# Perceiver's first attention: key splits turned by a transposing transfer, values in other groups

## The diff under test

The split keys of a batch are turned by one transfer with `transpose=True` into `k_turned`, from which two plain transfers fill `k_one` and `k_both`; `turn_keys` on TensorE and `turned_copy` on ScalarE are gone. The transfer for batch b+2 is issued in batch b, after its key split, and SyncE's other transfers are put in a new order around it. The unit tables are new: later value groups, earlier key splits, other places for the maxima, sums, queries and output. One of the normalised row buffers `y` is dropped to make room, so the prologue turns its rows in another order.

```diff
-TURN_U = (0, 3)
-VALUES_U = ({10: (0, 1, 2, 3), 13: (4,), 23: (5,), 24: (6, 7, 8), 25: (9, 10, 11)},
-            {9: (0,), 12: (1,), 17: (2, 3), 20: (4, 5), 22: (6,), 24: (7, 8), 25: (9, 10, 11)})
+VALUES_U = ({12: (0, 1, 2), 17: (3, 4, 5), 21: (6, 7), 25: (8, 9, 10, 11)},
+            {8: (0,), 12: (1,), 15: (2,), 16: (3, 4, 5, 6, 7), 25: (8, 9, 10, 11)})
 LAST_VALUES_U = 1
 LAST_VALUES = ((12,), (12,))
-HOLD_U = (5, 7)
-SUMS_U = (7, 14)
-MAX_U = ((6, 9, 11, 15, 17, 19, 21, 24), (5, 8, 10, 13, 15, 19, 21, 23))
-INVERT_STEP = (2, 5)
+HOLD_U = (8, 6)
+SUMS_U = (8, 4)
+MAX_U = ((3, 7, 10, 14, 17, 19, 21, 22), (3, 5, 8, 10, 13, 16, 17, 21))
+INVERT_STEP = (2, 6)
 NORM_STEP = (3, 7)
-PRODUCT_STEP = (6, 8)
-QUERY_STEP = (4, 5)
-OUT_STEP = 7
-ROPE_K, KEY_LOW_K = (5, 4), (12, 7)
-KEY_HIGH_U = (21, 15)
-QUERY_U = (15, 18)
-OUT_U = 21
+PRODUCT_STEP = (4, 8)
+QUERY_STEP = (5, 6)
+OUT_STEP = 8
+ROPE_K, KEY_LOW_K = (1, 1), (3, 6)
+KEY_HIGH_U = (12, 10)
+QUERY_U = (16, 19)
+OUT_U = 23
 SHIFT_U = 24
...
+        k_turned = sb("k_turned", [P, KT, P], F16)
...
+            def turn_keys(n):
+                sp.dma_start(k_turned[:, :, :], k_split[:, :, :, :].rearrange("p t a d -> p (t a d)"), transpose=True).then_inc(keys_turned, 16)
+
+            def place_keys(n, j):
+                turned = k_turned[:, :, :].rearrange("p t k -> p (t k)")
+                if isinstance(n, int) and n < 2:
+                    sp.wait_ge(keys_turned, 16 * (n + 1))
+                else:
+                    sp.wait_ge(score_ready, UNITS * (n - 1))
+                sp.dma_start(k_one[j][0:DC, :], turned[DC:P, 0:L]).then_inc(keys_placed, 16)
+                sp.dma_start(k_both[j][:, :], turned[:, 0:L]).then_inc(keys_placed, 16)
...
             def step(i):
                 for j in range(2):
                     b = 2 * i + j
                     if exists(b + 1):
-                        for piece in range(2):
-                            place_key_highs(b + 1, 1 - j, piece)
+                        if not (isinstance(b, int) and b == 0):
+                            place_keys(b + 1, 1 - j)
+                        sp.wait_ge(score_ready, UNITS * b + 1)
+                        place_queries(b + 1, 1 - j)
+                        if not (isinstance(b, int) and b == 0):
+                            sp.wait_ge(value_done, KT * b)
                         place_kv(b + 1, 1 - j)
-                        place_queries(b + 1, 1 - j)
-                    if exists(b + 4):
-                        load_next(b + 4, j)
...
                     if exists(b + 2):
+                        sp.wait_ge(key_low, b + 3)
+                        if exists(b + 4):
+                            load_keys(sp, b + 4, j)
+                        sp.wait_ge(keys_placed, 32 * (b + 2))
+                        if exists(b + 4):
+                            load_key_rest(sp, b + 4, j)
+                        turn_keys(b + 2)
                         place_maximum_queries(b + 2, j)
                     if exists(b + 1):
                         place_shift(b + 1, 1 - j)
...
-            def turned_copy(n, j, piece):
-                first, end = P * TURNS[piece][0], min(P * TURNS[piece][1], L)
-                act.wait_ge(turned_ready, 2 * n + piece + 1)
-                act.activation(k_both[j][:, first:end], w_bank[:, :].bitcast(F16)[:, 0:end - first], ACT.Copy).then_inc(keys_turned, 1)
...
-            def turn_keys(n, piece):
...
-                for t in range(first, end):
-                    last = pe.transpose(w_bank[:, :].bitcast(F16)[:, P * (t - first):P * (t - first) + P],
-                                        k_split[:, t, :, :].rearrange("p a d -> p (a d)"), ident16[:, :])
-                last.then_inc(turned_ready, 1)
```

More of the change, by code:

```diff
@@ L27 @@
 KEY_HALVES = ((0, 801), (801, 1601))
-TURNS = ((0, 8), (8, KT))
 RING = 7
@@ L153, in part_one, with load_keys, load_key_rest, load @@
         CONSTS = 6
-        def load(sp, b, j):
+        def load_keys(sp, b, j):
             src = a["ctx"][bass.ds(b, 1), :, :].rearrange("a l d -> (a l) d")
             sp.dma_start(raw[j][:, 0:FULL_T, :], src[0:FULL_T * P, :].rearrange("(p t) d -> p t d", t=FULL_T)).then_inc(keys_in[j], 16)
+        def load_key_rest(sp, b, j):
+            src = a["ctx"][bass.ds(b, 1), :, :].rearrange("a l d -> (a l) d")
             sp.dma_start(raw[j][0:TAIL, FULL_T, :], src[FULL_T * P:L, :]).then_inc(keys_in[j], 16)
+        def load(sp, b, j):
+            load_keys(sp, b, j)
+            load_key_rest(sp, b, j)
         products = sb("products", [P, KT, 2, DC])
@@ L191, in part_one @@
         kc_kr = first.y_t[:, :, :].rearrange("p c (a d) -> p (c a) d", d=DC)
-        y_rest = sb("y_rest", [P, 2, GT, D])
-        y = [first.y[:, :, :], y_rest[:, 0, :, :], y_rest[:, 1, :, :], first.y[:, :, :]]
+        y_rest = sb("y_rest", [P, GT, D])
+        y = [first.y[:, :, :], y_rest[:, :, :], first.y[:, :, :], y_rest[:, :, :]]
         m_bank = [ctx.enter_context(nc.psum_tensor(f"m_bank{k}", [P, 1024], F32)) for k in range(2)]
@@ L205, in part_one @@
         kv_placed = sem("kv_placed")
-        turned_ready = sem("turned_ready")
         keys_turned = sem("keys_turned")
-        k_one_placed = [sem(f"k_one_placed{piece}") for piece in range(2)]
+        keys_placed = sem("keys_placed")
         q_max_placed = [sem(f"q_max_placed{j}") for j in range(2)]
@@ L271, in _, with place_query_highs, place_query_lows, place_queries @@
         def _(sp):
-            def place_queries(n, j):
+            def place_query_highs(n, j, part):
+                e, to = part
+                sp.dma_start(q_both[j][DC * to:DC * to + DC, HH * e:HH * e + HH, :], q_hi[DC * e:DC * e + DC, j, :, :]).then_inc(query_placed, 16)
+            def place_query_lows(n, j):
                 sp.wait_ge(query_low, 2 * ((n - j) // 2) + 2 if isinstance(n, int) else n - j + 2)
                 for e in range(2):
[L276 to L279, removed]
+                    sp.dma_start(q_shift[j][0:DC, HH * e:HH * e + HH, :], q_lo[DC * e:DC * e + DC, j, :, :]).then_inc(query_placed, 16)
+            def place_queries(n, j):
+                for part in ((0, 0), (0, 1), (1, 0), (1, 1)):
+                    place_query_highs(n, j, part)
+                place_query_lows(n, j)
             def place_kv(n, j):
@@ L286, in place_maximum_queries @@
                 sp.wait_ge(query_high, 2 * ((n - j) // 2) + 2 if isinstance(n, int) else n - j + 2)
-                sp.dma_start(q_max[j][:, :, :], q_hi[:, j, :, :]).then_inc(q_max_placed[j], 16)
-            def place_key_highs(n, j, piece):
-                first, end = P * TURNS[piece][0], min(P * TURNS[piece][1], L)
-                sp.wait_ge(keys_turned, 2 * n + piece + 1)
-                sp.dma_start(k_one[j][0:DC, first:end], k_both[j][DC:P, first:end]).then_inc(k_one_placed[piece], 16)
+                sp.dma_start(q_max[j][:, 0:4, :], q_hi[:, j, 0:4, :]).then_inc(q_max_placed[j], 16)
+                if not (isinstance(n, int) and n < 2):
+                    sp.wait_ge(keys_turned, 16 * (n + 1))
+                sp.dma_start(q_max[j][:, 4:8, :], q_hi[:, j, 4:8, :]).then_inc(q_max_placed[j], 16)
+            def turn_keys(n):
[3 more added lines that the diff above has]
+                if isinstance(n, int) and n < 2:
+                    sp.wait_ge(keys_turned, 16 * (n + 1))
+                else:
+                    sp.wait_ge(score_ready, UNITS * (n - 1))
+                sp.dma_start(k_one[j][0:DC, :], turned[DC:P, 0:L]).then_inc(keys_placed, 16)
+                sp.dma_start(k_both[j][:, :], turned[:, 0:L]).then_inc(keys_placed, 16)
             def place_shift(n, j):
@@ L298, in place_shift @@
                              shift_row[:, :]).then_inc(shift_placed, 16)
-            def load_next(n, j):
-                sp.wait_ge(products_made, n - 1)
-                load(sp, n, j)
             def step(i):
@@ L353, in _ @@
             sp.wait_ge(job_ready, 4)
+            sp.wait_ge(key_low, 1)
+            turn_keys(0)
             place_kv(0, 0)
-            for piece in range(2):
-                place_key_highs(0, 0, piece)
+            place_keys(0, 0)
             for piece in range(2):
                 place_first_queries(piece)
+            sp.wait_ge(key_low, 2)
+            sp.wait_ge(keys_placed, 32)
+            turn_keys(1)
+            place_keys(1, 1)
             place_maximum_queries(1, 1)
             place_queries(0, 0)
-            load_next(2, 0)
-            load_next(3, 1)
+            for n in range(2):
+                sp.wait_ge(products_made, n + 1)
+                load(sp, n + 2, n)
             place_shift(0, 0)
@@ L427, in query_copy @@
                     act.wait_ge(query_placed, QUERY_DMAS * 2 * tile)
-                    act.wait_ge(q_max_placed[1], 16 * tile)
+                    act.wait_ge(q_max_placed[1], 32 * tile)
                     if isinstance(tile, int) and tile == 1:
@@ L431, in query_copy @@
                     else:
```

(41 more changed lines are left out.)

## What the kernel has to compute

```python
def _L0_xattn_ref(hidden_q, kv_c, Wq, w_kc_q, w_kc_kv, W_qr, W_kr, Wo):
    q_hk = (hidden_q @ Wq.T).reshape(b, s, H, K)
    q_big = jnp.einsum('bshk,hkq->bshq', q_hk, w_kc_q)
    kv_rope = kv_c * cos[None] + _rotate_half(kv_c) * sin[None]
    q_r = jnp.einsum('bshq,hqr->bhsr', q_big, W_qr)
    k_r = jnp.einsum('bld,hdr->bhlr', kv_rope, W_kr)
    scores = jnp.einsum('bhsr,bhlr->bhsl', q_r, k_r)
    attn = jax.nn.softmax(scores, axis=-1)
    ctx_c = jnp.einsum('bhsl,bld->bhsd', attn, kv_rope)
    ctx_lat = jnp.einsum('bhsd,hkd->bshk', ctx_c, w_kc_kv)
    return ctx_lat.reshape(b, s, H * K) @ Wo.T
...
x = x + _L0_xattn_ref(_layernorm(x, axis=-1), ctx_512, ...)
```

## Where the time went without the edit

| what | value |
|---|---|
| median of 3 runs | 1729.53 us (1728.76 to 1730.5) |
| profiled execution, its own time | 1733.22 us |
| its span | 1731.4 us |
| PE busy | 1657.8 us, 96% |
| POOL busy | 1093.4 us, 63% of the span |
| DVE busy | 1093.1 us, 63% |
| ACT busy | 739.0 us, 43% |
| granted TensorE clock, mean | 0.99 |

### Profiler output for the unedited kernel

One profiled execution on the slowest core, in us unless ns is written; L12 is line 12 of the kernel. 1 busy time (PEld: TensorE's weight loads), 2 busy tenths in 40 slices (PEclk: granted clock), 3 DMA queues, 4 the chain that ended last, 5 costly groups with the idle time before them and its releaser, 6 DMA issues. The chain is left out here.

```text
span 1731.4 us, 25774 instructions
## 1 busy us (share of the span) xinstructions
PE 1657.8 (96%) x8354; PEld 730.8 (42%) x8354; DVE 1093.1 (63%) x1755; ACT 739.0 (43%) x1369; POOL 1093.4 (63%) x484
## 2 busy tenths in 40 slices
PE   7799999999999999999999999999999999999998
PEld 7433332332423323233233332333655554656554
DVE  5457665676566756666567656659555567655676
ACT  2345545454455455454545545544323420324320
POOL 1189999999999999999999999993101200001200
PEclk9799999999999999999999999999999999999999
DMA  8131112111121111111111112100611100021000
GB/s 275 50 119 47 40 36 60 49 36 36 39 66 39 36 39 52 50 39 36 55 53 33 39 36 60 31 24 15 262 46 30 25 1 12 13 54 23 11 1 25
DMA packets 61563, 86.47 MB, mean 50 GB/s; under 512 B 20186, under 2 KB 48290, under 8 KB 60260
## 3 DMA queue, kind: packets, MB, share of 16 engines
q1 hardware_dynamic: 61508, 85.75, 16.7%
HBM read 44.43 MB, written 2.16 MB: 27 GB/s over the span
## 5 line engine op out<-in xcount | busy, mean ns | idle before, releaser
L415 POOL TENSOR_TENSOR shared<-shared 128x1024 f32<-128x1024 f32 x372 | 918.2, 2470 | 100.1 <-ACT shared L483 74.8
L555 DVE TENSOR_REDUCE maxes<-m_bank 128x1 f32<-128x801 f32 (+1 forms) x512 | 482.4, 984 | 383.9 <-PE m_bank L688 383.0
L483 ACT ACTIVATE shared<-s_bank 128x512 f32<-128x512 f32 (+1 forms) x832 | 474.4, 599 | 446.6 <-PE s_bank L709 433.1
L720 PE MATMUL v_bank<-shared,kv_both 128*64 128x512 f32 (+1 forms) x1664 | 407.9, 608 | 0.0
L706 PE MATMUL s_bank<-q_both,k_both 128*128 128x512 f16 (+1 forms) x832 | 324.3, 390 | 17.3 <-ACT shared L483 13.0
L709 PE MATMUL s_bank<-q_shift,k_one 65*128 65x512 f16 (+1 forms) x832 | 318.2, 383 | 1.6 <-DMA q_shift<-shift_row 1.6
L706 PEld LDWEIGHTS s_bank<-q_both,k_both 128*128 128x128 f16 (+1 forms) x832 | 81.1, 97 | 351.1 <-ACT shared L483 209.5
L1173 POOL TENSOR_TENSOR xs<-xs,xmax 128x512 f32<-128x512 f32 x32 | 33.4, 1043 | 257.8 <-DVE xmax L1392 257.8
L720 PEld LDWEIGHTS v_bank<-shared,kv_both 128*64 128x64 f32 (+1 forms) x1664 | 99.8, 136 | 203.8 <-issue 153.4
L688 PE MATMUL m_bank<-k_one,q_max 64*128 64x512 f16 (+2 forms) x512 | 131.4, 337 | 10.2 <-DVE maxes L555 8.9
L688 PE MATMUL m_bank<-k_both,q_max 64*128 64x512 f16 (+2 forms) x512 | 131.4, 337 | 0.0
(11 more groups left out here) (176 smaller groups left out, 1756.3 us busy)
## 6 DMA issues: line engine op xcount, KB each, us to landing
kv_both<-kv_next SPq DMA_DIRECT2D x32, 416.0 KB, 2.9
raw<-in_ctx SPq DMA_DIRECT2D x32, 384.0 KB
q_both<-q_hi SPq DMA_DIRECT2D x128, 64.0 KB, 2.0
wo<-in_wo SPq DMA_DIRECT2D x2, 2048.0 KB, 11.3
k_one<-k_both SPq DMA_DIRECT2D x32, 128.0 KB, 2.2
q_shift<-q_lo SPq DMA_DIRECT2D x64, 64.0 KB, 2.0
wide_k<-in_zeros SPq DMA_DIRECT2D x2, 2048.0 KB, 17.8
q_max<-q_hi SPq DMA_DIRECT2D x31, 128.0 KB, 2.1
```

Of the source, the lines that this page charges most:

```text
L415: pool.tensor_tensor(sums[j][0:rows(k), :, :], before[0:rows(k), :, :], probs[k % RING][0:rows(k), :, :], ALU.add).then_inc(sum_added, 1)
L483: act.activation(probs[k % RING][0:n_rows, half, :], s_bank[u % 2][0:n_rows, :], ACT.Exp).then_inc(exp_done, 1)
L555: dve.tensor_reduce(maxes[:, g, part:part + 1], m_bank[r][:, 0:end - first], AX.X, ALU.max).then_inc(max_taken, 1)
L720: last = pe.matmul(v_bank[DC * half:DC * half + DC, :], kv[j][0:rows(t), t, :], probs[t % RING][0:rows(t), half, :], start=(t == 0), stop= ...
```

## Measured

Change in run time: -1.0%.

The changed kernel takes 1711.99 us (1711.63 to 1713.79, 4 runs) against 1729.14 us for the kernel before in the same comparison. The ratio is 0.9899, 95% interval 0.9888 to 0.9911: 17 us faster, less than half of the 37 us forecast.

The account below looks back on a forecast made before the run. TensorE was taken to set the period, about 35.2 us a batch, with GpSimd next at 33.5. Keeping 1.3 us over 30 batches: 1729.5 - 39 + 2 (prologue) = 1692 us, 8 in 10 between 1674 and 1730.

Parts of the forecast that it names:

- three savings a batch: TensorE in the attention batches: 1.05 + 0.4 + 0.3 = 1.75 us a batch, bringing it just to GpSimd's 33.5 us.
- fewer value groups: TensorE's value groups: eleven instead of fourteen in two batches, saving about 0.3 us a batch.
- the wait: TensorE at the fifth score: the 0.43 us waiting for ScalarE goes with its two key copies, counted as 0.4 us.
- the price of a transpose: TensorE's 13 key transposes a batch: 23.2 us over 286 of them, so 1.05 us a batch removed.
- What GpSimd was said to do: GpSimd in the batches: 33.5 us of work, 1.7 us under TensorE's period, which the savings would bring TensorE down to.
- The discount of 13 us: Batches: TensorE and GpSimd, equally loaded, never mesh fully, so 1.3 us of 1.7 kept, 39 us over 30 batches.
- The prologue: Before the first maxima: waiting for a transposing transfer and two copies loses 2 us.
- The transposing transfer: Key transfer, without a row of its own: about 4 us assumed; the plain 416 KB copy lands in 2.9 us.
- the feared 15 us: Rival: a 15 us transfer delays every second batch's first score some 6 us, 96 us, near 1786; slower 0.17.

## Looking back

### Why the prediction was wrong

The direction was right and the size was not: 37 us forecast, 17 us measured. The main cause of the measured gain is that the 13 transposes a batch left TensorE, which still sets the period. With them put back into the changed kernel it took 1732.72 us, 20.7 us more and 3 to 4 us above the kernel before (ratio 1.0016); all the rest of the change together, new tables included, thus gives nothing. It is not that the rest does nothing: between the first and the last score it takes 12 to 13 us of work off TensorE and adds 15 us of waiting.

The forecast took three savings a batch, 1.05 us for the transposes, 0.4 for a wait and 0.3 for fewer value groups, 52 us over 30 batches, and kept 39 of them. Measured between the first and the last score, the transposes gave some 22 us instead of 31, the rest of TensorE's work 12 to 13 instead of 9, and the waits took 15 us where they were to give 12. That is 20 us between the scores of the profiled executions; the medians lie 17 us apart. The steps that failed are the wait, by 27 us, and the price of a transpose, by some 9.

**The price of a transpose.** I took the 13 transposes at their busy time, 1.05 us a batch. Put back, they cost 0.69 us a batch. Eight of them are busy for 0.61 us but hold the next score back by only 0.44 us, 0.055 us each, since the tail of the last lies under the next matmul. The Trainium skill gives this distance for bare matmuls (TensorE: Matmul & The Clock Gate, "Wait — 56ns, not 53.3ns?"): start to start 55.6 ns for 128 columns at the full clock. The trace agrees, with 0.44 us for eight. This term was half as large again as what they cost.

**The wait for ScalarE.** I read the idle 0.43 us of TensorE, ended by an exponential, as the price of ScalarE's two copies, and counted 0.4 us a batch as removed with them. (I called it the fifth score; it is the seventh.) With 11 of the 13 transposes and most of the copies cut from the kernel before, 0.35 us of it stayed, so the copies were worth about 0.08 us. The rest is the round through the two score banks: the third of three scores that follow each other bare starts 1.45 us after the first, because the first must be computed, turned into exponentials and handed back. ScalarE itself stands idle for 0.36 us before each two exponentials there, so it is not its load that makes TensorE wait. With the exponentials halved, from 0.60 to 0.38 us, the round was 1.24 us, and the kernel took 12.3 us less, 9.4 of them between the first and the last score: the wait is on the path.

What stands between scores fills the round. In the old order, cutting the transposes and copies brought 11.5 us, 0.38 us a batch, which is just what the first group gave back; the second group turned into a wait of the same length. In the changed kernel the labelled wait for exponentials grew from 8.5 to 17.1 us in 800 us, and waits of 8.1 us for VectorE came on top. The transposes' going is not the reason there: with them put back the wait was 17.4 us. It comes with the new order of values, maxima and transfers; which part of that order brings it was not tried.

**What GpSimd was said to do.** The forecast kept 1.3 of 1.75 us a batch, because GpSimd with 33.5 us of work would be met. It was not the limit: with 1.6 us a batch less to do on GpSimd the changed kernel took 1710.41 us, the same within the intervals, and its time went into waiting. The discount of 13 us was put in for a wrong reason; it covered by luck a part of the 32 us by which the three savings were too large.

**The smaller terms.** The prologue was put at 2 us lost; the first score comes 1.2 us later. Runs that leave the changed prologue as it is have their first score anywhere from 74.4 to 77.4 us, so this loss is not clear of that spread. The transposing transfer was put at about 4 us and lands in 4.6, with no wait behind it, so the feared 15 us did not come. The Trainium skill gives transposing transfers nearly the speed of plain ones (Advanced Engine Details and Errata, "X-Bar Transpose (TRN2)"); here a plain copy of the same 416 KB lands in 2.7 us, so the trace does not quite agree. The 0.3 us a batch for fewer value groups could not be isolated: with the old groups alone put into the new order the kernel took 1825.09 us, with 47.0 us of waits for the maxima in 800 and a granted clock that fell, neither of which is the overhead of a group.

The transfer and the early key split in the old order took 1744.33 us, slower than the kernel before. The new tables are therefore worth about 32 us beside the transfer, though beside the kernel before they only pay the transfer's way. Which of them does it is open.

How the remaining loss divides between the round through the score banks and VectorE's handoffs was not settled further than by the halved exponentials.

### What to carry to other kernels

Price the removal of short pipelined instructions by the distance between the starts around them, not by their busy time, and look at what follows: where the next step waits for a buffer to come round, the removed work becomes a wait. A wait that ends on an engine need not be caused by the load of that engine; see first whether it stands idle too, and follow one round through the buffers between the two. In a schedule set by tables, parts moved singly can cost far more than the whole change moves, so their single values do not add up.

### What the hardware showed beside this

GpSimd's sums and VectorE's key products seem to hold each other up. In the changed kernel the same product takes 1.89 us in one batch and 3.90 us in the next (start us, duration us):

```profile
700.16 1.89 DVE L564 TENSOR_TENSOR products<-raw,turns 128x1664 f32<-128x1664 f32 x1
...
720.96 3.90 DVE L564 TENSOR_TENSOR products<-raw,turns 128x1664 f32<-128x1664 f32 x1
```

GpSimd's sums have a median of 2.35 us and a longest of 4.04 us in the same trace, so the mean of 2.49 us that the forecast used seems to hold a share of this contention. The Trainium skill describes it as an exclusive lock on a port that both engines read through (SBUF — State Buffer, "SBUF: two separate sides"), which fits a product that takes 2.0 us longer, most of a sum of 2.35 us. No run here took the contention away, so what it costs was not measured.
